# Attention: the mask added by VectorE in the instruction that takes each head's maximum, in place of mask products on TensorE

## The chip, the cores and the metric

One core of a Trainium2 chip runs the whole program. The metric is the time of one execution in microseconds on the device. Three runs of the kernel before took 1208.53, 1209.95 and 1212.96 us; the median is 1209.95 us.

## The reference, cut to what matters

The program is two layers of a mixed model on x of 32 sequences of 128 tokens with 128 features: a gated wavelet, a routed feed-forward part with 32 experts, a recurrence over the tokens, and then a trunk of two transformer layers with local attention. The change lies in the attention of the trunk:

```python
q, k, v = split(shift_token(x) @ wqkv)              # 8 heads of 64
q, k = l2norm(q) * qs, l2norm(k) * ksc
q, k = rotary_xpos(q, k)
sim = einsum('bhwid,bhwjd->bhwij', q * 8.0, look_around(k))
sim = where((i < j) | (i > j + 64) | (j == -1), -finfo.max, sim)
attn = softmax(sim, axis=-1)
x = x + (attn @ look_around(v)) @ wo
x = x + feed_forward(layernorm(shift_token(x)))     # exact GELU gate
```

The window is 64 tokens and a query sees its own and the previous window. With 128 tokens a sequence, that is one 128x128 matrix of scores per head in which the entries with i < j or i > j + 64 are masked.

## The kernel before, in words

The program has four phases: dispatch (wavelet and routing), experts, recurrence, and the trunk (`trunk_phase`, line 994 on). The trunk holds features on partitions (`xl`), and works on a block, which is one sequence (32 a layer, b = 0 to 31), and on a group of four blocks (8 a layer, g = 0 to 7). For a group TensorE projects q, k and v (`project`, `project_v`) into a ring of three PSUM banks. VectorE's `rotate` reads a bank twice (a product with sines into `ut`, one with cosines into `kT` or `qT`), SyncE swaps the halves of heads by DMA from `ut` to `t2`, and GpSimd adds (`add`, line 1111). ScalarE takes squares, TensorE sums them, and a chain of VectorE (`floor`, `correction`, `root`) and ScalarE (logarithm, exponential, square) makes inverse norms. k is scaled by them on VectorE (`scale_k`); q's norms go into `sc8` (a scale per token and head) and are applied later, as the scale of the exponential.

Each block then goes through this chain. `scores(b)` on TensorE fills two of three PSUM banks `p_s`, one for heads 0, 2, 4, 6 (j = 0) and one for heads 1, 3, 5, 7 (j = 1). For each it first multiplies an identity in bf16 by `mask4` (the mask four times side by side, 0 or -1e20), which writes the mask to the bank (line 1269), and then adds the four heads' products (line 1273). `maxima(b)` on VectorE reduces each bank to four negated maxima `nm` (line 1766), and multiplies by `sc8` into `bias` (line 1771). `exps(b, j)` on ScalarE makes the exponentials with that scale and bias and a sum output, 128 columns at a time (line 1542). `invert` on VectorE takes reciprocals of the sums, `divide` on GpSimd multiplies (line 1117), `transpose_p` on TensorE transposes into `p_t` (line 1284), ScalarE copies to `prT`, `output` on TensorE makes `p_o` (line 1300), VectorE copies it (`keep_o`), `out_project` follows (line 1312), and `residual` on VectorE adds to `xl`.

The order on every engine is written out by hand: each engine has a function `slot(s)` that lists, for s modulo 4, what it issues, so that work of block s, of the two blocks behind it and of the next groups is interleaved. VectorE's slot s holds `maxima(s + 1)`, TensorE's holds `scores(s + 2)` and ScalarE's `exps(s + 2, 0)` and `exps(s + 2, 1)`. The engines meet through semaphores of `AttentionSignals` only: `scores(b)` waits until the first half of the exponentials of block b - 1 is done (`a.exp`, half 2b - 2 of a count), since it needs that bank; `maxima(b)` waits for the scores (`a.S`) and for the exponentials of block b - 2; `exps` waits for `bias`; TensorE's claim of a ring bank waits for VectorE's release (`a.rel`).

The feed-forward part of a layer follows its attention (`feed`), and uses the same PSUM banks. Some work of the second layer's group 0 (functions named `early`) is done during the first layer's feed-forward part.

Of the kernel before, what the change touches and what calls it, by code (L numbers as in the profile page):

```python
# [15 lines left out]
ALU, ACT = mybir.AluOpType, mybir.ActivationFunctionType  # L16
X = mybir.AxisListType.X
# [976 lines left out]
def trunk_phase(nc, r, xl, x2T, out):  # L994
# [4 lines left out]
    with ExitStack() as ctx:  # L999
# [9 lines left out]
        sc8 = kit.sb("sc8", [N, 2, 4, 2, 4])  # L1009
        nm, bias = kit.sb("nm", [N, 2, 2, 4]), kit.sb("bias", [N, 2, 2, 4])  # L1010
# [5 lines left out]
        p_s = [kit.ps(f"p_s{i}", [128, 512]) for i in range(3)]  # L1016
# [23 lines left out]
        def half(b, j):  # L1040

            return 2 * b + j

        def last_block(layer, g, w="kq"):

            return max(number[layer][x, g, c] for x in w for c in range(4))
# [5 lines left out]
        def last_norm(layer, g):  # L1052

            return max([item[layer]["rq", g, 0]] + [item[layer]["rk", g, c] for c in range(4)])
# [137 lines left out]
        def _(pe):  # L1192
            def attention(layer):
                a = at[layer]
# [64 lines left out]
                def scores(b):  # L1259
                    if not 0 <= b < B:  # L1260
                        return
                    g, u = divmod(b, 4)
                    if b >= 1:
                        pe.wait_ge(a.exp, half(b, 1) - 2)
                    pe.wait_ge(a.rel, last_norm(layer, g) + 1)
                    pe.wait_ge(a.add, last_block(layer, g, "q") + 1)
                    to = [p_s[half(b, j) % 3] for j in range(2)]
                    for j in range(2):
                        pe.matmul(to[j][:, :], r.ident_h[:, :], r.mask4[:, :], start=True, stop=False, skip_group_check=True)  # L1269
                    for c in range(4):  # L1270
                        for j in range(2):
                            rows, toks = slice(64 * j, 64 * j + 64), slice(128 * u, 128 * u + 128)
                            m = pe.matmul(to[j][:, 128 * c:128 * c + 128], qT[rows, g % 2, c, toks], kT[rows, g % 2, c, toks],  # L1273
                                          start=False, stop=True, skip_group_check=True)
                    m.then_inc(a.S, 1)

                def transpose_p(b, j):
# [38 lines left out]
                def slot(s):  # L1316
                    g, u = divmod(s, 4)
                    if u == 0:
                        output(s - 1)
                        project("q", g + 1, 3)  # L1320
                        scores(s + 2)
                        transpose_p(s, 1)
                        square_sums(g + 1)
                        project_v(g, 3)
                    elif u == 1:
                        project_v(g + 1, 2)
                        project_v(g + 1, 0)
                        output(s - 1)
                        transpose_p(s, 0)
                        scores(s + 2)  # L1330
                        q_norms(g + 1)
                        transpose_p(s, 1)
# [3 lines left out]
                    elif u == 2:  # L1336
                        output(s - 1)
                        k_norms(g + 1, 1)
                        k_norms(g + 1, 2)
                        transpose_p(s, 0)  # L1340
                        project("k", g + 2, 3)
                        project("q", g + 2, 1)
                        project("k", g + 2, 1)
                        scores(s + 2)
                        project("k", g + 2, 0)
                        transpose_p(s, 1)
                        out_project(s - 1)
                        output(s)
                    else:
                        transpose_p(s, 0)  # L1350
                        project("k", g + 2, 2)
                        project("q", g + 2, 0)
                        scores(s + 2)
                        transpose_p(s, 1)
                        project("q", g + 2, 2)
                        project_v(g + 1, 1)
                        transpose_p(s + 1, 0)
# [323 lines left out]
        def _(dve):  # L1681
            def attention(layer):
                a = at[layer]
# [74 lines left out]
                def maxima(b):  # L1758
                    if not 0 <= b < B:
                        return  # L1760
                    g, u = divmod(b, 4)
                    dve.wait_ge(a.S, b + 1)
                    if b >= 2:
                        dve.wait_ge(a.exp, half(b - 2, 1) + 1)
                    for j in range(2):
                        m = dve.tensor_reduce(nm[:, b % 2, j, :], p_s[half(b, j) % 3][:, :].rearrange("p (c n) -> p c n", c=4),  # L1766
                                              X, ALU.max, negate=True)
                    m.then_inc(a.nm, 1)
                    dve.wait_ge(a.nm, b + 1)
                    dve.wait_ge(a.rel, item[layer]["rq", g, 0] + 1)  # L1770
                    dve.tensor_tensor(bias[:, b % 2, :, :], nm[:, b % 2, :, :], sc8[:, g % 2, u, :, :], ALU.mult).then_inc(a.bias, 1)  # L1771

                def invert(b, j):
                    if not 0 <= b < B:
# [27 lines left out]
                def slot(s):  # L1802
                    g, u = divmod(s, 4)
                    if u == 0:
                        invert(s, 0)
                        rotate("k", g + 1, 2)
                        maxima(s + 1)
                        rotate("q", g + 1, 0)
                        invert(s, 1)
                        rotate("q", g + 1, 2)  # L1810
                    elif u == 1:
                        keep_o(s - 2)
                        keep_v(g, 1)
                        maxima(s + 1)
                        rotate("q", g + 1, 3)
                        floor(g + 1)
# [9 lines left out]
                    elif u == 2:  # L1826
                        q_scales(g + 1)
                        maxima(s + 1)
                        residual(s - 3)
                        invert(s, 1)  # L1830
                        scale_k(g + 1, 3)
                        scale_k(g + 1, 0)
                        scale_k(g + 1, 1)
                        scale_k(g + 1, 2)
                        keep_o(s - 1)
                    else:
                        rotate("k", g + 2, 3)
                        rotate("q", g + 2, 1)
                        invert(s, 0)
                        maxima(s + 1)  # L1840
                        invert(s, 1)
                        rotate("k", g + 2, 1)
                        rotate("k", g + 2, 0)
                        keep_o(s - 1)
                        residual(s - 2)
# [165 lines left out]
```

## Time and profile before

The times are the device's; the profile is of one further execution.

| | us |
|---|---|
| median of three runs | 1209.95 |
| lowest, highest | 1208.53, 1212.96 |
| the profiled execution's own time | 1208.22 |
| its span, first to last instruction | 1206.4 |
| busy: TensorE matmul (PE) | 925.8 |
| busy: VectorE (DVE) | 864.9 |
| busy: GpSimd (POOL) | 659.0 |
| busy: ScalarE (ACT) | 606.7 |

Busy time is the time in which an engine has at least one instruction of its own under way. Consecutive instructions of an engine overlap by a few tens of ns, so that the spacing of their starts is shorter than their duration. PEld is TensorE's loading of weights, which runs beside its matmuls. A clock of 1.00 is TensorE's full 2.4 GHz. In the trace a name like `tr_p_s` is the tile `p_s` of the trunk phase; L1766 is line 1766.

### The profile page before, as it was taken

To read this page: it belongs to the slowest core of one execution; us is meant where nothing else is said; L and a number is where in the kernel's file an instruction comes from. 1 tells how busy PE (TensorE), PEld (TensorE's weight loads), DVE (VectorE), ACT (ScalarE), POOL (GpSimd) and SP (SyncE) were. 2 spreads that over 40 slices of the span, in tenths; PEclk is the share of its full clock that TensorE was granted. 3 is DMA by queue.
4 is the path that set the end of the run, shared out by engine and by line. 5 is a ranking of instruction groups with operands and counts; after the bars stand their busy time and mean duration, and the time that the engine had idled before them with its cause. 6 is when DMAs were issued, how large, how long until landed. Compare 5 with 4: busy or idle time off the path is not lost.

```text
span 1206.4 us, 21158 instructions
## 1 busy us (share of the span) xinstructions
PE 925.8 (77%) x5937; PEld 668.8 (55%) x5937; DVE 864.9 (72%) x2061; ACT 606.7 (50%) x1747; POOL 659.0 (55%) x631
## 2 busy tenths in 40 slices
PE   7332310999935666568999999989989999999887
PEld 5100100999924555435777767655557767776654
DVE  6676630677744444358999999579789999996786
ACT  3312200344412222227888888833478888888332
POOL 1577776344367777446666666413156666664110
PEclk9555555799955555579999999999999999999999
DMA  9971111777611111122222222002022222220001
GB/s 268 257 197 51 49 51 44 193 250 248 210 49 53 52 52 52 36 70 71 71 71 71 71 72 71 2 11 60 1 71 71 71 71 72 71 72 1 10 27 35
DMA packets 107435, 100.31 MB, mean 83 GB/s; under 512 B 29666, under 2 KB 78028, under 8 KB 107340
## 3 DMA queue, kind: packets, MB, share of 16 engines
q1 hardware_dynamic: 99004, 82.18, 25.4%
q0 software_dynamic: 8192, 16.76, 4.7%
q8 instruction: 43, 0.70, 0.2%
q14 instruction: 52, 0.43, 0.1%
q10 hardware_dynamic: 144, 0.25, 0.1%
HBM read 33.94 MB, written 31.65 MB: 54 GB/s over the span
## 4 chain that ended last, share of the span: by engine, by line
PE 40%; DVE 7%; issue 5%; ACT 2%; POOL 2%; SPq 1%; DMA 0%; DVEq 0%; POOLq 0%
PE tr_p_s L1273 5%; PE tr_p_t L1284 5%; PE tr_ring L1312 4%; PE tr_p_o L1300 4%; PE tr_ring L1215 3%; PE tr_p_o L1452 2%; PE tr_ring L1218 2%; PE tr_p_s L1269 2%; PE tr_ring L1216 2%; PE tr_ring L1256 1%; SPq L1069 1%; PE tr_ring L1237 1%; DVE tr_kT L1923 1%; PE tr_ring L1226 1%; DVE tr_stats L1883 1%
## 5 line engine op out<-in xcount | busy, mean ns | idle before, releaser
L1542 ACT ACTIVATE tr_pr<-tr_p_s,tr_bias,tr_sc 128x128 f32<-128x128 f32 x512 | 227.0, 458 | 12.7 <-DVE tr_bias L1771 12.4
L1117 POOL TENSOR_TENSOR tr_pr<-tr_pr,tr_rinv 128x512 f32<-128x512 f32 x128 | 132.5, 1041 | 114.0 <-DVE tr_rinv L1779 113.9
L301 POOL DMA_INDIRECT xbuf<-ds_x1tok,ds_dest x128 | 130.3, 1018 | 74.7 <-issue 40.0
L786 POOL DMA_INDIRECT rc_rows<-obuf,r_ix x128 | 125.5, 980 | 48.6 <-issue 38.7
L894 ACT ACTIVATE rc_hr<-rc_p_w,r_bias 128x32 f32<-128x32 f32 x128 | 36.7, 287 | 142.2 <-PE rc_p_w L877 142.2
L1111 POOL TENSOR_TENSOR tr_kT<-tr_kT,tr_t 128x512 f32<-128x512 f32 x64 | 81.6, 1276 | 45.8 <-DMA tr_t<-tr_ut 43.6
L1542 ACT ACTIVATION_READ_ACCUMULATOR tr_pr<-tr_p_s,tr_bias,tr_sc 128x1 f32 x512 | 105.6, 206 | 0.0
L1698 DVE TENSOR_TENSOR tr_ut<-tr_ring,r_tab 128x512 f32<-128x512 f32 x128 | 87.5, 684 | 19.8 <-ACT tr_sq L1503 16.1
L1553 ACT ACTIVATE tr_prT<-tr_p_t 128x512 f32<-128x512 f32 x128 | 77.1, 602 | 45.9 <-PE tr_p_t L1284 45.5
L1111 POOL TENSOR_TENSOR tr_qT<-tr_qT,tr_t 128x512 f32<-128x512 f32 x64 | 87.5, 1377 | 21.7 <-DMA tr_t<-tr_ut 20.3
L1766 DVE TENSOR_REDUCE tr_nm<-tr_p_s 128x4 f32<-128x512 f32 x128 | 81.9, 680 | 22.7 <-PE tr_p_s L1273 22.5
L1503 ACT ACTIVATE tr_sq<-tr_ring 128x512 f32<-128x512 f32 x128 | 76.4, 599 | 36.6 <-PE tr_ring L1218 31.7
L877 PE MATMUL rc_p_w<-rc_hr,r_Wh 128*128 128x32 f32 x254 | 71.2, 374 | 24.7 <-ACT rc_hr L894 24.7
L1284 PE MATMUL tr_p_t<-r_cst,tr_pr 128*128 128x128 f32 x512 | 81.5, 282 | 4.9 <-ACT tr_prT L1553 3.5
L877 PEld LDWEIGHTS rc_p_w<-rc_hr,r_Wh 128*128 128x128 f32 x254 | 66.3, 321 | 33.5 <-ACT rc_hr L894 33.5
L1273 PEld LDWEIGHTS tr_p_s<-tr_kT,tr_qT 64*128 64x128 f32 x1024 | 62.5, 188 | 27.5 <-issue 27.5
L1171 POOL TENSOR_TENSOR tr_rs<-tr_vs,tr_minus_half 128x4 f32<-128x4 f32 x16 | 16.2, 1014 | 111.5 <-DVE tr_vs L1891 111.5
L1273 PE MATMUL tr_p_s<-tr_kT,tr_qT 64*128 64x128 f32 x1024 | 74.7, 286 | 0.0
L1300 PE MATMUL tr_p_o<-tr_prT,tr_vt 128*64 128x128 f32 x1024 | 70.0, 279 | 1.4 <-ACT tr_prT L1553 1.4
L1284 PEld LDWEIGHTS tr_p_t<-r_cst,tr_pr 128*128 128x128 f32 x512 | 56.5, 140 | 25.2 <-issue 12.1
L1215 PE MATMUL tr_ring<-tr_hh,r_wqkv_high 128*128 128x512 f32 x128 | 60.3, 471 | 11.7 <-DVE tr_kT L1700 4.1
L1300 PEld LDWEIGHTS tr_p_o<-tr_prT,tr_vt 128*64 128x64 f32 x1024 | 54.6, 137 | 21.3 <-issue 17.1
(225 smaller groups left out, 2376.0 us busy)
## 6 DMA issues: line engine op xcount, KB each, us to landing
tr_t<-tr_ut SPq DMA_DIRECT2D x512, 64.0 KB, 2.0
xbuf<-ds_zero SPq DMA_DIRECT2D x5, 2048.0 KB, 17.5
ex_xe<-xbuf SPq DMA_DIRECT2D x32, 320.0 KB, 3.1
obuf<-ex_oe SPq DMA_DIRECT2D x32, 320.0 KB, 2.3
ex_we<-in_L_ffn_w SPq DMA_DIRECT2D x96, 64.0 KB, 2.5
ds_xtok<-in_x SPq DMA_DIRECT2D x4, 512.0 KB, 6.1
xbuf<-ds_x1tok,ds_dest POOLq DMA_INDIRECT x128
r_xc<-in_x SPq DMA_DIRECT2D x4, 512.0 KB
```

The lines of the kernel that those rows point to most:

```text
L301: pool.indirect_dma_start(xbuf, bass.IndirectOffsetOnAxis(ap=dest[:, b, k:k + 1], axis=0), x1tok[:, b, :], None, bounds_check=SLOTS - 1, o ...
L786: pool.indirect_dma_start(rows[:, u, k, :], None, obuf, bass.IndirectOffsetOnAxis(ap=r.ix[:, c, k:k + 1], axis=0)).then_inc(s_g[u], 16)
L877: pe.matmul(p_w[u % 2][:, B * t:B * t + B], Wh[:, :], prev, start=False, stop=True, skip_group_check=True).then_inc(s_mm, 1)
L1111: pool.tensor_tensor(to, to, t2[:, n % HOPS, :], ALU.add).then_inc(a.add, 1)
L1117: pool.tensor_tensor(pr[:, b % 2, j, :, :], pr[:, b % 2, j, :, :], rinv[:, b % 2, j, :, None].to_broadcast([N, 4, N]), ALU.mult).then_inc( ...
L1215: pe.matmul(to[:, :], r.wqkv_high[:, layer, q:q + 128], high, start=True, stop=False)
L1273: m = pe.matmul(to[j][:, 128 * c:128 * c + 128], qT[rows, g % 2, c, toks], kT[rows, g % 2, c, toks], start=False, stop=True, skip_group_ch ...
L1284: t = pe.transpose(p_t[:, 128 * c:128 * c + 128], pr[:, b % 2, j, c, :], ident)
L1300: m = pe.matmul(p_o[64 * j:64 * j + 64, 128 * c:128 * c + 128], vt[:, g % 2, u, DH * h:DH * h + DH], prT[:, j, c, :], start=True, stop=Tru ...
L1542: e = act.activation(pr[:, b % 2, j, c, :], p_s[half(b, j) % 3][:, 128 * c:128 * c + 128], ACT.Exp, scale=sc8[:, g % 2, u, j, c:c + 1], bi ...
L1698: dve.tensor_tensor(ut[:, n % HOPS, :].rearrange("p (b n) -> p b n", b=4), src, r.tab[:, layer, t + 1, None, :].to_broadcast([128, 4, N]), ...
L1766: m = dve.tensor_reduce(nm[:, b % 2, j, :], p_s[half(b, j) % 3][:, :].rearrange("p (c n) -> p c n", c=4), X, ALU.max, negate=True)
```

## The change

The two mask products of a block are left out of `scores`, and the score products start their region of the bank instead of adding to it. In `maxima` the two reductions over a whole bank are replaced by eight `tensor_tensor_reduce`, one per head: each adds the mask (the first 128 columns of `mask4`, bf16) to the head's 128 columns in place in PSUM, and gives the maximum of the sum, starting from -3e38. The maxima are no longer negated, so `bias` is now made by a three-operand instruction with a factor of -1.

```diff
@@ scores
                     to = [p_s[half(b, j) % 3] for j in range(2)]
-                    for j in range(2):
-                        pe.matmul(to[j][:, :], r.ident_h[:, :], r.mask4[:, :], start=True, stop=False, skip_group_check=True)
                     for c in range(4):
                         for j in range(2):
                             rows, toks = slice(64 * j, 64 * j + 64), slice(128 * u, 128 * u + 128)
                             m = pe.matmul(to[j][:, 128 * c:128 * c + 128], qT[rows, g % 2, c, toks], kT[rows, g % 2, c, toks],
-                                          start=False, stop=True, skip_group_check=True)
+                                          start=True, stop=True, skip_group_check=True)
                     m.then_inc(a.S, 1)
@@ maxima
                     for j in range(2):
-                        m = dve.tensor_reduce(nm[:, b % 2, j, :], p_s[half(b, j) % 3][:, :].rearrange("p (c n) -> p c n", c=4),
-                                              X, ALU.max, negate=True)
+                        for c in range(4):
+                            part = p_s[half(b, j) % 3][:, 128 * c:128 * c + 128]
+                            m = dve.tensor_tensor_reduce(part, part, r.mask4[:, 0:128], 1.0, -3.0e38, ALU.add, ALU.max,
+                                                         nm[:, b % 2, j, c:c + 1])
                     m.then_inc(a.nm, 1)
                     dve.wait_ge(a.nm, b + 1)
                     dve.wait_ge(a.rel, item[layer]["rq", g, 0] + 1)
-                    dve.tensor_tensor(bias[:, b % 2, :, :], nm[:, b % 2, :, :], sc8[:, g % 2, u, :, :], ALU.mult).then_inc(a.bias, 1)
+                    dve.scalar_tensor_tensor(out=bias[:, b % 2, :, :], in0=nm[:, b % 2, :, :], scalar=-1.0,
+                                             in1=sc8[:, g % 2, u, :, :], op0=ALU.mult, op1=ALU.mult).then_inc(a.bias, 1)
```

## Rows read from the trace of the kernel before

**Rows 1.** The page: busy time, share of the span and instructions of each engine.

```profile
PE 925.8 (77%) x5937; PEld 668.8 (55%) x5937; DVE 864.9 (72%) x2061; ACT 606.7 (50%) x1747; POOL 659.0 (55%) x631
```

**Rows 2.** Windows of one group: us, each engine's busy us, TensorE's granted clock, DMA.

```profile
655.89:687.22 31.33, 31.27 (x251) 22.23 (x250) 29.25 (x57) 26.15 (x85) 21.02 (x19) 1.00 0.28 69
...
990.69:1021.84 31.15, 30.83 (x248) 21.99 (x247) 28.60 (x56) 26.14 (x85) 21.02 (x19) 1.00 0.29 70
```

**Rows 3.** Waits of VectorE, 593 to 750 us: total, times, longest.

```profile
DVE tr_nm L1766 <- PE tr_p_s L1273: 4.6, 10, 0.7
DVE tr_nw L1726 <- ACT tr_r0s L1524: 3.4, 5, 0.7
DVE tr_ut L1698 <- ACT tr_sq L1503: 2.9, 10, 0.4
```

**Rows 4.** Timeline of TensorE, one block: start, us, instruction.

```profile
642.16 0.60 PE L1269 MATMUL tr_p_s<-r_mask,r_ident_h 128*128 128x512 bf16 x2
642.69 1.16 PE L1273 MATMUL tr_p_s<-tr_kT,tr_qT 64*128 64x128 f32 x16
```

**Rows 5.** Instructions of four lines: ns min/median/max, first and last start.

```profile
L1766 DVE TENSOR_REDUCE tr_nm<-tr_p_s x128: 657/680/693, 545.3 to 1110.6; 128x4 f32<-128x512 f32 x128
...
L1883 DVE BATCH_NORM_STATS2 tr_stats<-tr_ring x64: 278/281/301, 785.5 to 1184.8; 128x6 f32<-128x128 f32 x64
...
L1897 DVE TENSOR_SCALAR tr_kT<-tr_ring,tr_mv,tr_rs x64: 396/402/411, 788.2 to 1188.3; 128x128 f32<-128x128 f32 x64
...
L1771 DVE TENSOR_TENSOR tr_bias<-tr_nm,tr_sc x64: 166/168/1251, 546.6 to 1111.4; 128x8 f32<-128x8 f32 x64
```

**Rows 6.** Timeline of VectorE, from three stretches.

```profile
643.90 1.29 DVE L1766 TENSOR_REDUCE tr_nm<-tr_p_s 128x4 f32<-128x512 f32 x2 [0.32 <-PE tr_p_s L1273]
645.23 0.17 DVE L1771 TENSOR_TENSOR tr_bias<-tr_nm,tr_sc 128x8 f32<-128x8 f32 x1
...
645.94 0.68 DVE L1700 TENSOR_TENSOR tr_qT<-tr_ring,r_tab 128x512 f32<-128x512 f32 x1
646.54 0.17 DVE L1779 RECIPROCAL tr_rinv<-tr_sums 128x4 f32<-128x4 f32 x1
646.62 0.66 DVE L1698 TENSOR_TENSOR tr_ut<-tr_ring,r_tab 128x512 f32<-128x512 f32 x1
...
785.52 0.89 DVE L1883 BATCH_NORM_STATS2 tr_stats<-tr_ring 128x6 f32<-128x128 f32 x4
...
788.20 1.37 DVE L1897 TENSOR_SCALAR tr_kT<-tr_ring,tr_mv,tr_rs 128x128 f32<-128x128 f32 x4 [1.16 <-POOL tr_rs L1171]
...
803.02 0.75 DVE L1912 SCALAR_TENSOR_TENSOR tr_pr<-tr_p_s,r_b1l,tr_vt 128x512 f32<-128x512 f32 x1
803.68 0.37 DVE L1888 BATCH_NORM_AGGREGATE tr_mv<-tr_stats 128x2 f32<-128x6 f32 x4
```

**Rows 7.** Timeline of ScalarE, exponentials of one half.

```profile
646.11 0.46 ACT L1542 ACTIVATE tr_pr<-tr_p_s,tr_bias,tr_sc 128x128 f32<-128x128 f32 x1
646.45 0.21 ACT L1542 ACTIVATION_READ_ACCUMULATOR tr_pr<-tr_p_s,tr_bias,tr_sc 128x1 f32 x1
646.54 0.46 ACT L1542 ACTIVATE tr_pr<-tr_p_s,tr_bias,tr_sc 128x128 f32<-128x128 f32 x1
```

**Rows 8.** Chain that ended last, tail of the first layer: start, us, what.

```profile
763.99 0.43 PE tr_p_s L1269 x2
...
765.56 0.04 DVE tr_nm L1766
...
767.09 1.65 ACT tr_pr L1542 x7
...
769.01 0.61 PE tr_p_s L1269 x2
```

**Rows 9.** Windows beside the steady stretch.

```profile
540.00:560.00 20.00, 17.27 (x107) 10.33 (x106) 16.34 (x29) 13.97 (x48) 8.47 (x7) 0.89 0.35 84
...
785.00:803.00 18.00, 14.86 (x80) 10.84 (x80) 13.10 (x42) 6.64 (x10) 2.06 (x2) 1.00 0.00 0
```

## The prediction

> **What bounds the kernel now.** I read the engine totals first, then the timeline by line to find the stage that the diff touches, then busy time by windows inside it. The maxima of both attention layers lie between 545 and 1111 us of the span [rows 5], with the feed-forward part of the first layer between them. TensorE and VectorE are the two engines with most work [rows 1]. Inside attention the work repeats once in four blocks (a block is one sequence of 128 tokens, all eight heads); I cut the windows at the start of one instruction that occurs once a group, `root`. A group takes 31.2 us (two of nine windows are shown); TensorE is busy 30.8 to 31.3 us of it, VectorE 28.6 to 29.3 (mean 28.8), ScalarE 26.1, GpSimd 21.0 [rows 2]. So TensorE sets the pace, and VectorE has only about 2.4 us of room in a group. The waits of VectorE in five groups say what that room is: 4.6 us for score products, 3.4 us for `r0s` of ScalarE, 2.9 us for squares [rows 3]. The first goes if TensorE is early. The second (0.63 to 0.7 us once a group) is a chain that VectorE itself starts and cannot outrun. Twelve groups (48 of the 64 blocks of both layers) run like this; the other 16 blocks are the lead-in and the tail of each layer, where VectorE has less beside and a block takes 5 us or a little more, from one pair of mask products to the next [rows 8].
>
> **Removed from TensorE.** Two mask products a block, 128 in all. From the start of the first to the start of the score products is 0.53 us [rows 4], and the chain of waits charges them 0.43 to 0.61 us [rows 8]; I take 0.50 us a block. TensorE's need falls from 31.2 to 31.2 - 4 x 0.5 = 29.2 us a group. The score products themselves keep their number and shape; only the start flag changes, which I cost at nothing: the same 16 matmuls move the same data.
>
> **Removed from VectorE.** Two reductions a block over 128x512. They run back to back and end in a wait for themselves; from 643.90 the pair takes 1.29 us, the bias instruction follows at 645.23, and the two would be 0.60 us each by their spacing [rows 6]. The wait for the last result stays, so 1.20 us a block goes.
>
> **Added to VectorE.** Eight `tensor_tensor_reduce` a block over 128x128, 512 in all, each reading PSUM and a bf16 mask, writing PSUM back, and giving a maximum through an accumulator output. No row shows this operation on VectorE, so I build it from neighbours, counting start to start and not durations, since neighbours overlap. A 128x128 statistics instruction on PSUM comes every (0.89 - 0.28)/3 = 0.20 us; that is the floor. The 512-column products come every 0.60 us, the three-operand form with a scalar every 0.66 us: 0.06 us more, so 0.26 us for the main part [rows 5, 6]. The accumulator output is the second term. On ScalarE each of the 512 activations with a sum output is followed by a row of its own, ACTIVATION_READ_ACCUMULATOR, which delays the next by 0.09 us [rows 7]; a small VectorE instruction is followed by the next after 0.08 us [rows 6]. I take 0.08. Sum: t = 0.34 us each, 8 x 0.34 = 2.72 us a block. Bounds: 0.20 us if the read of the accumulator hides wholly under the main part; 0.49 us if the main part costs as much as the 128x128 form with two pointer scalars, (1.37 - 0.40)/3 = 0.32 us, and the read a whole small instruction of 0.17 us [rows 5, 6]. I stay at 0.34, near the rows of the three-operand form, since the scalars here are immediates.
>
> The Trainium skill, VectorE: DVE Perf Modes, section "Two Vector instructions with no wait between them", says that an op that also writes out its accumulator is two instructions, a main one and an accumulator read; by that the "one instruction" of the change is sixteen a block. No row here shows it on VectorE; ScalarE's rows agree in kind. The Trainium skill, Vector Engine (DVE) Microarchitecture Reference, section "Measured stream behaviour on trn2", gives a fixed cost of about 75 ns an instruction and 1.04 ns a column: an estimate from it is 133 + 75 + 75 = 283 ns for the pair, and the sum below would come to about 1250 us instead.
>
> The bias instruction changes from two to three operands on 8 columns. Its median is 168 ns and its longest 1251 ns [rows 5]; I add 0.03 us (bounds 0 and 0.06, the surcharge of the three-operand form). VectorE's load per block grows by A = 2.72 - 1.20 + 0.03 = 1.55 us.
>
> **What lies beside what.** In a steady group VectorE would need 28.8 + 4 x 1.55 = 35.0 us, plus the 0.63 us that it must wait for `r0s`: 35.6 us, against 29.2 for TensorE. VectorE becomes the bound and the whole gain of TensorE is lost under it. Group: 35.6 - 31.2 = +4.4 us; twelve groups: +53 us. ScalarE waits for the bias of both halves, then come four exponentials of 0.43 us each [rows 7]; scores of the next block wait for the first four of them. This loop (scores 1.1 to 1.2 [rows 4], maxima and bias 2.9, exponentials 1.8, hand-overs 0.2, about 6.0 us) is shorter than the 8.9 us that a block would then take, so it does not bind in the steady part. Behind the longer maxima on VectorE's queue stand the rotations that free TensorE's ring of three banks and start the swap DMAs; they all come later by the same amount, which is the same VectorE time, counted once.
>
> In the lead-in and the tail the loop does bind: in the tail VectorE's maxima follow the scores, the exponentials follow the bias that VectorE makes of them, the next mask products follow the fourth exponential [rows 8]. There a block changes by 1.55 - 0.50 = +1.05 us, 16 blocks: +17 us. The feed-forward stages, experts and recurrence have none of the changed instructions: nothing.
>
> Sum: 53 + 17 = +70 us on the profiled execution's 1208.2 us (span 1206.4, 1.8 us around it), 1278 us. The median of the runs shown is 1210, 1.7 us higher: 1280 us is my number.
>
> **Rivals.** In general the change is 12 x (4A - 1.8) + 16 x (A - 0.5), with A = 8t - 1.17 and a group never below TensorE's 29.2 us.
>
> 1. Accumulator and main part stand one behind the other in full, t = 0.49: A = 2.75, +110 +36, about 1356 us. For it: VectorE's rows with pointer scalars are far above the floor. Against: ScalarE's pair overlaps.
> 2. The instruction is at its floor, t = 0.20: A = 0.43, VectorE needs 28.8 + 1.7 + 0.6 = 31.1 us a group, as long as before, the tail as before: about 1210 us, no change.
> 3. The other side: TensorE sets the pace all through, because the reduction instruction is at the floor and VectorE's waits for TensorE and ScalarE (8.0 us of 10.9 in five groups) and the bias instructions that run far over their median shrink together when TensorE is early. Its place is the steady group, its price up to 4 x 0.5 = 2.0 us a group, 24 us, and 1 us at the ends: 1185 us. It decides once A is under about 0.1 us, that is t under 0.16 us; the floor of 0.20 in the rows speaks against it. A part of the gain (over 6 us) needs A under 0.32, t under 0.19 us.
> 4. VectorE as the bound leaves TensorE at 29.2 of 35.6 us, 82%, and its granted clock falls to the lower level. For it: a lead-in window has TensorE busy 86% and a clock of 0.89. Against: a window at 83% has 1.00 [rows 9]. If in six groups half of TensorE's work ran at the lower of its two levels (1.2 instead of 2.4 GHz), it would need 29.2 x 1.5 = 44 us there, 8.2 us over my 35.6: +49 us, about 1330 us.
>
> Chances: forecast (t from 0.26 to 0.42) 0.74; rival 1 0.12; rival 2 0.06; rival 3 0.04; rival 4 0.04. At t = 0.26 the formula gives 1210 + 22 + 7 = 1239, at 0.42 1210 + 84 + 27 = 1321; 8 in 10 lies from 1236 to 1332 us. A measurement of this kernel can tell 0.5% (6 us) from no change. Faster by over that: rival 3, 0.04. Within: half of rival 2 and 0.01 of the low edge of the forecast's case, 0.04. Slower: 0.92.
>
> **What the profile of after would show.** Right: 512 rows of the new instruction of about 0.3 us, beside 512 accumulator rows on VectorE, spaced 0.34 us as a pair; VectorE at 97% or more in the steady windows and TensorE near 82%; groups of 35.6 us; no VectorE wait for score products in the steady part; TensorE waiting for rotations and `rr`. Wrong: a spacing of the new instruction under 0.26 or over 0.42 us; groups with both TensorE and VectorE idle for over 2 us (then a hand-over, not VectorE's load, sets the pace); a granted clock below 1.00 in steady windows; or a stage outside attention whose length moves.

## The result, and the profile after

The changed kernel takes 1249.2 us (median; before 1209.6 us in the same set). The ratio is 1.0304, 95% interval 1.0275 to 1.0333: slower by 3.0%, 39 us where 70 us were forecast. A second measurement of the same two kernels gave 1.0294 (1.0245 to 1.0343). The profiled execution took 1252.8 us against 1208.2 us before, so its 44.6 us are 5 us more than the medians differ. One execution of e12_eleven (below), of 2848.6 us against 1273.9 to 1275.4 us in its three others, is left out of the times.

From the page of the changed kernel, its busy times, then the chain that ended last by engine (shares of the span), then the new instruction's groups (busy us, mean ns of one, idle time before):

```profile
PE 929.0 (74%) x5809; PEld 673.4 (54%) x5809; DVE 915.4 (73%) x2957; ACT 606.6 (48%) x1747; POOL 658.3 (53%) x631
...
DVE 26%; PE 13%; issue 11%; ACT 6%; POOL 1%; SPq 1%; DVEq 0%; DMA 0%; POOLq 0%; ACTq 0%
...
L1766 DVE CUSTOM_DVE_ANT_0 tr_p_s<-tr_p_s,r_mask 128x128 f32<-128x128 f32 x512 | 129.8, 325 | 10.5 <-PE tr_p_s L1271 10.5
...
L1766 DVE DVE_READ_ACCUMULATOR2_ANT tr_nm<- 128x1 f32 x512 | 71.8, 140 | 0.0
```

Against [rows 1], VectorE is busy 50 us longer. TensorE is busy no less (929.0 against 925.8 us) although it has 128 matmuls fewer. The chain of the kernel before was mostly TensorE; now VectorE has twice TensorE's share. The same line of the kernel before:

```profile
PE 40%; DVE 7%; issue 5%; ACT 2%; POOL 2%; SPq 1%; DMA 0%; DVEq 0%; POOLq 0%
```

In the changed kernel's page the new operation stands as two rows, one for the main part and one for reading the accumulator, 512 times each. Three groups of the changed kernel (us; busy us of PE, PEld, DVE, ACT, POOL; granted clock; DMA):

```profile
632.16:665.30 33.14, 30.49 (x242) 21.34 (x243) 31.77 (x112) 26.13 (x86) 20.98 (x19) 1.00 0.27 65
...
731.60:765.83 34.23, 31.80 (x242) 22.68 (x244) 31.86 (x113) 25.71 (x85) 21.00 (x19) 0.95 0.26 63
...
987.62:1021.85 34.23, 31.82 (x242) 22.69 (x244) 31.83 (x113) 26.23 (x86) 20.96 (x19) 0.95 0.26 62
```

Against 31.2 us in [rows 2], an undisturbed group takes 33.14 us, of which VectorE is busy 31.77 and TensorE 30.5: they have changed places. Five others take 34.2 to 34.3 us with the same VectorE work, and in them the granted clock has a mean of 0.95. With the first full group of each layer (33.3 us at 0.95, 34.05 us at 0.90; the same two took 30.2 us before), seven of the twelve group windows are under 1.00; before none was. What VectorE waits for in four undisturbed groups, and then what TensorE waits for (total us, times, longest):

```profile
DVE tr_nw L1724 <- ACT tr_r0s L1522: 2.8, 4, 0.7
DVE tr_ut L1696 <- ACT tr_sq L1501: 1.4, 4, 0.3
```

```profile
PE tr_ring L1247 <- DVE tr_rr L1734: 3.0, 4, 0.8
PE tr_ring L1215 <- DVE tr_qT L1698: 2.7, 4, 0.7
PE tr_ring L1226 <- DVE tr_qT L1698: 2.0, 4, 0.5
```

VectorE's wait for score products of [rows 3] is gone. `r0s` and the squares stay. TensorE, which waited for almost nothing in a steady group, now waits for VectorE's rotations and for `rr` (and 0.8 us in the four groups for `scale_k`). VectorE's maxima of one block in the timeline, where [rows 6] had one pair of 1.29 us:

```profile
644.90 0.27 DVE L1766 CUSTOM_DVE_ANT_0 tr_p_s<-tr_p_s,r_mask 128x128 f32<-128x128 f32 x1
645.09 0.14 DVE L1766 DVE_READ_ACCUMULATOR2_ANT tr_nm<- 128x1 f32 x1
645.09 0.33 DVE L1766 CUSTOM_DVE_ANT_0 tr_p_s<-tr_p_s,r_mask 128x128 f32<-128x128 f32 x1
645.34 0.14 DVE L1766 DVE_READ_ACCUMULATOR2_ANT tr_nm<- 128x1 f32 x1
645.34 0.33 DVE L1766 CUSTOM_DVE_ANT_0 tr_p_s<-tr_p_s,r_mask 128x128 f32<-128x128 f32 x1
...
647.01 0.17 DVE L1771 SCALAR_TENSOR_TENSOR tr_bias<-tr_nm,tr_sc 128x8 f32<-128x8 f32 x1
```

The new instruction comes every 0.249 us (645.09 to 645.34), not every 0.34 us. From its first start to the bias instruction it is 2.11 us; before it was 645.23 - 643.90 = 1.33 us. A block costs VectorE 0.78 us more, not 1.55.

Inside one of the 34.2 us groups (us, PE busy, granted clock, DMA):

```profile
736.00:741.00 5.00, 4.43 (x30) 0.89 0.01 3
741.00:746.00 5.00, 5.00 (x29) 0.77 0.11 26
746.00:751.00 5.00, 5.00 (x39) 1.00 0.44 107
```

TensorE is granted 0.89 and 0.77 here, that is, some stretch at its lower level, and it is busy without a pause in the second window. In this group VectorE then waits 1.4 us for squares, where it waits 0.34 us in an undisturbed one: that is 1.0 of the 1.1 us.

```profile
DVE tr_ut L1696 <- ACT tr_sq L1501: 1.4, 1, 1.4
```

### The profile page after: what moved, and what is told of

It reads as the page before. It is cut to its first block, busy times and chain, and to the rows that moved or that the text cites. A ratio compares the mean times of both kernels' runs of the same rounds, so it can differ in the third digit from the quotient of the medians.

```text
span 1251.0 us, 21798 instructions
## 1 busy us (share of the span) xinstructions
PE 929.0 (74%) x5809; PEld 673.4 (54%) x5809; DVE 915.4 (73%) x2957; ACT 606.6 (48%) x1747; POOL 658.3 (53%) x631
## 4 chain that ended last, share of the span: by engine, by line
DVE 26%; PE 13%; issue 11%; ACT 6%; POOL 1%; SPq 1%; DVEq 0%; DMA 0%; POOLq 0%; ACTq 0%
DVE tr_p_s L1766 7%; DVE tr_nm L1766 3%; DVE tr_ut L1696 3%; ACT tr_pr L1540 2%; PE tr_p_o L1450 2%; DVE tr_kT L1698 2%; PE tr_p_s L1271 2%; DVE xl L1791 1%; DVE tr_oT L1801 1%; PE tr_p_t L1282 1%; DVE tr_qT L1698 1%; DVE tr_vt L1707 1%; SPq L1069 1%; PE tr_ring L1215 1%; DVE tr_kT L1924 1%
## 5 line engine op out<-in xcount | busy, mean ns | idle before, releaser
L1766 DVE CUSTOM_DVE_ANT_0 tr_p_s<-tr_p_s,r_mask 128x128 f32<-128x128 f32 x512 | 129.8, 325 | 10.5 <-PE tr_p_s L1271 10.5
L1282 PE MATMUL tr_p_t<-r_cst,tr_pr 128*128 128x128 f32 x512 | 86.5, 294 | 6.4 <-ACT tr_prT L1551 4.5
L1271 PE MATMUL tr_p_s<-tr_kT,tr_qT 64*128 64x128 f32 x1024 | 78.5, 295 | 5.8 <-ACT tr_pr L1540 5.7
L1215 PE MATMUL tr_ring<-tr_hh,r_wqkv_high 128*128 128x512 f32 x128 | 64.3, 503 | 23.4 <-DVE tr_qT L1698 11.4
L1271 PEld LDWEIGHTS tr_p_s<-tr_kT,tr_qT 64*128 64x128 f32 x1024 | 66.0, 197 | 26.4 <-issue 12.6
L1282 PEld LDWEIGHTS tr_p_t<-r_cst,tr_pr 128*128 128x128 f32 x512 | 58.6, 146 | 30.4 <-issue 17.4
L1766 DVE DVE_READ_ACCUMULATOR2_ANT tr_nm<- 128x1 f32 x512 | 71.8, 140 | 0.0
```

The lines of the kernel that those rows point to most:

```text
L1215: pe.matmul(to[:, :], r.wqkv_high[:, layer, q:q + 128], high, start=True, stop=False)
L1282: t = pe.transpose(p_t[:, 128 * c:128 * c + 128], pr[:, b % 2, j, c, :], ident)
L1766: m = dve.tensor_tensor_reduce(part, part, r.mask4[:, 0:128], 1.0, -3.0e38, ALU.add, ALU.max, nm[:, b % 2, j, c:c + 1])
```

## The experiments

Two theories at first. *Load*: VectorE's work sets the steady pace, so each us that it works or waits in a group costs one. *Hand-over*: the longer chain from scores over maxima and exponentials to the next scores sets it. A third, *clock*, came from the windows above. All ratios are to the kernel before on the same chip. The edits are shown shortened; `...` stands for what is left out.

### Each half alone

```diff
  # e1_pe_only, from before: mask products out, reductions as they were
- for j in range(2): pe.matmul(to[j], ident_h, mask4, start=True, stop=False)
  # e2_dve_only, from after: mask products back in
+ for j in range(2): pe.matmul(to[j], ident_h, mask4, start=True, stop=False)
- ... start=True, stop=True        # score products
+ ... start=False, stop=True
```

> The mask products are left out and the reductions stay as before, so the mask is not applied at all. Load theory (in the changed kernel VectorE's load sets the steady pace): what TensorE gives back shows only here. TensorE needs 29.2 us a group, VectorE 28.8 us and about 1 us of waits, so groups of about 29.9 us instead of 31.2 and about 0.5 us less a block at the ends: 1210 - 16 - 8 = about 1186 us (1178 to 1196). Rival (the mask products were hidden beside other work): 1210 us. Clock theory (a TensorE that idles some 8% falls to its lower level now and then): some windows under 1.00 and groups of 31 us among them, about 1195 to 1200 us.

Measured: 0.9884 (0.9825 to 0.9943), 1196.3 us. Groups of 30.0 to 30.9 us:

```profile
649.35:679.31 29.96, 29.22 (x240) 21.38 (x240) 28.62 (x57) 25.89 (x85) 21.05 (x19) 1.00 0.28 68
...
977.65:1008.58 30.93, 29.71 (x242) 21.43 (x244) 29.41 (x57) 26.06 (x86) 20.99 (x19) 1.00 0.29 70
```

The gain from TensorE is real but only 14 us: with 29.2 to 29.7 us of work it meets VectorE, which is busy 28.6 to 29.5 us and waits 1.3 to 1.5 us. The expected 24 us left that wait too small, and VectorE's bias instruction took longer than before (see "One copy moved into the wait"). All windows of the steady part have a clock of 1.00.

> The mask products stay and the eight new instructions a block are added in place of the reductions (the mask is added twice, which changes no weight). Load theory: groups of 33.1 us as in the changed kernel's undisturbed groups, TensorE at 31 of 33, hence clock 1.00 everywhere, so no groups of 34.2; ends 0.78 us a block: 1210 + 23 + 12 = 1245 us, no slower than the changed kernel although it has 128 products more. Clock theory off (the dips have nothing to do with TensorE's idle time): groups of 34.2 remain, 1255 us or more. Hand-over rival (the chain scores, maxima, bias, exponentials sets the pace of every block): the products lengthen it by 0.5 us a block, groups of 35.1 us, about 1275 us.

Measured: 1.0345 (1.0276 to 1.0413), 1253.8 us.

```profile
633.01:666.40 33.39, 31.57 (x245) 21.95 (x248) 31.86 (x112) 26.31 (x86) 20.97 (x19) 1.00 0.27 65
...
1023.09:1057.91 34.82, 33.18 (x245) 23.29 (x248) 32.06 (x113) 26.23 (x86) 20.95 (x19) 0.95 0.26 62
```

Undisturbed groups take 33.4 us, near the 33.1 expected of the load and far from the 35.1 of the hand-over. But the dips are still there, in five of twelve windows, although TensorE is busy 31.6 of 33.4 us. So the expectation that they go with TensorE's idle share was wrong, and the 1245 us were missed by 9.

The tails of the layers, where blocks follow each other without other work, show the hand-over by itself. Starts of the score products in the first layer's last blocks, from the timelines:

| kernel | TensorE a block | VectorE a block | from block to block |
|---|---|---|---|
| before | 0 | 0 | 5.20, 5.19 us |
| e1_pe_only | -0.5 | 0 | 4.77, 4.74 us |
| e3_noacc (below) | -0.5 | +0.39 | 5.06, 5.06 us |
| e4_half (below) | -0.25 | +0.39 | 5.38, 5.39 us |
| after | -0.5 | +0.78 | 5.46, 5.47 us |
| e2_dve_only | 0 | +0.78 | 6.01, 6.00 us |

The two columns add: 5.2 + 0.78 = 6.0, less 0.5 = 5.5. There the chain is the bound, as forecast.

### What the accumulator costs

```diff
  # e3_noacc, from after; nm is set to 0 once
- tensor_tensor_reduce(part, part, mask4[:, 0:128], 1.0, -3.0e38, ALU.add, ALU.max, nm[...])
+ tensor_tensor_reduce(part, part, mask4[:, 0:128], 1.0, -3.0e38, ALU.add, ALU.max, None)
```

> The changed kernel with its new instructions giving no accumulator output: they add the mask in place and no maximum is formed, the bias is zero. If the accumulator read has a price of its own, the spacing falls from 0.249 to about 0.20 us, 0.39 us a block: groups 33.1 - 1.6 = 31.6 us, total 1249 - 19 - 6 = about 1224 us. Rival (the read hides under the main part and 0.249 is the main part's own): spacing 0.249, 1249 us.

Measured: 1.0043 (1.0012 to 1.0073), 1216.0 us. VectorE's timeline of one block's eight instructions and the bias:

```profile
645.69 1.68 DVE L1766 CUSTOM_DVE_ANT_0 tr_p_s<-tr_p_s,r_mask 128x128 f32<-128x128 f32 x8
647.40 0.17 DVE L1770 SCALAR_TENSOR_TENSOR tr_bias<-tr_nm,tr_sc 128x8 f32<-128x8 f32 x1
```

With one instruction's mean duration of 0.29 us, (1.68 - 0.29)/7 = 0.199 us each: the same floor as the statistics instruction of [rows 6]. The accumulator's price is thus 0.05 us an instruction, 0.40 us a block, 25 us in all; 33 us went. Of the dips one window of twelve (0.90) is left; that the other 8 us went with them fits, but was not tested by itself.

### Half of it

```diff
  # e4_half, from after: bank j = 0 as before, bank j = 1 as after
+ pe.matmul(to[0], ident_h, mask4, start=True, stop=False)
+ if j == 0: m = dve.tensor_reduce(nm[:, b % 2, 0, :], p_s[...], X, ALU.max)
+ else:      # four new instructions
```

> Half the change: the bank of j = 0 gets its mask from TensorE and its maxima from one reduction, the bank of j = 1 has four of the new instructions. Load theory: VectorE +0.39 us a block, TensorE -0.25 us; VectorE 28.8 + 1.6 + 1.0 to 1.4 of waits = 31.4 to 31.8 us a group against 31.2, ends +0.14 us a block: 1210 + 5 + 2 = about 1217 us (1210 to 1224). Rival (cost is linear in the number of new instructions): halfway between before and after, 1230 us.

Measured: 1.0075 (1.0045 to 1.0105), 1220.6 us.

```profile
591.27:622.25 30.98, 29.81 (x240) 21.85 (x244) 29.61 (x85) 26.11 (x86) 21.03 (x19) 1.00 0.28 68
...
653.21:684.51 31.30, 29.91 (x240) 21.86 (x244) 29.95 (x84) 26.06 (x86) 21.07 (x19) 1.00 0.28 69
```

Eleven of the twelve groups take 30.9 to 31.6 us, about as before; one (897.59 to 931.94) takes 34.35 us at a granted clock of 0.85, where before it was 30.2 us. The cost is not linear: VectorE had room for nearly all of the first half, and the second half costs 28 us. The load theory said 1217. The profiled execution was the fastest of ten (1213.6 us), so the trace shows 4 us less than the median has.

### One instruction a bank

```diff
  # e5_wide, from after
- for c in range(4): tensor_tensor_reduce(part_c, part_c, mask4[:, 0:128], ..., nm[:, b % 2, j, c:c + 1])
+ tensor_tensor_reduce(p_s[...], p_s[...], mask4[:, :], 1.0, -3.0e38, ALU.add, ALU.max, nm[:, b % 2, j, 0:1])
- in0=nm[:, b % 2, :, :]
+ in0=nm[:, b % 2, :, 0:1].to_broadcast([N, 2, 4])
```

> The changed kernel with one new instruction a bank over 512 columns in place of four over 128: it adds the mask to four heads and gives one maximum for all four, which serves each head as its shift (a softmax is the same under any shift). Load theory with a fixed part per instruction: eight at 0.249 us are 8 x (0.116 + 0.133), so two are 2 x (0.116 + 0.533) = 1.30 us, A = +0.10 us a block. VectorE 28.8 + 0.4 + 1.3 of waits = 30.5 us a group, ends -0.4 us a block: 1210 - 8 - 6 = about 1196 us (1188 to 1203). Rival (the cost lies in the columns, in reading and writing PSUM or in the mask operand, not in the number of instructions): no better than the changed kernel, about 1245 us.

Measured: 0.9900 (0.9869 to 0.9930), 1200.6 us: faster than before and 48 us under the changed kernel.

```profile
642.55 0.69 DVE L1765 CUSTOM_DVE_ANT_0 tr_p_s<-tr_p_s,r_mask 128x512 f32<-128x512 f32 x1
643.16 0.14 DVE L1765 DVE_READ_ACCUMULATOR2_ANT tr_nm<- 128x1 f32 x1
643.16 0.73 DVE L1765 CUSTOM_DVE_ANT_0 tr_p_s<-tr_p_s,r_mask 128x512 f32<-128x512 f32 x1
643.81 0.14 DVE L1765 DVE_READ_ACCUMULATOR2_ANT tr_nm<- 128x1 f32 x1
643.98 0.22 DVE L1770 SCALAR_TENSOR_TENSOR tr_bias<-tr_nm,tr_sc 128x8 f32<-128x8 f32 x1
```

```profile
654.77:685.73 30.96, 29.70 (x242) 21.43 (x244) 29.60 (x65) 26.10 (x86) 21.02 (x19) 1.00 0.29 70
```

Two at 0.61 to 0.65 us take 1.43 us to the bias, against 1.33 before and 2.11 after: A = 0.10 us, as expected. So moving the mask to VectorE and off TensorE can pay; cutting it into 128 columns is what lost. It is not quite the same result: this form gives one maximum for four heads. The shared shift should leave the softmax as it is as long as the maxima of four heads lie within the exponent's range of each other.

### One copy moved into the wait

```diff
  # e6_keepv_first, from after, VectorE's slot u == 1; e11_wide_keepv the same from e5_wide
+ keep_v(g + 1, 0)
  correction(g + 1)
  root(g + 1)
  invert(s + 1, 0)
- keep_v(g + 1, 0)
```

> The changed kernel with one copy of v (0.60 us) moved on VectorE from behind correction and root to ahead of them, into the 0.70 us in which VectorE waits for r0s. Load theory (each us that VectorE is busy or waits in a group is on the path): groups 33.1 - 0.6 = 32.5 us, total 7 us less than the changed kernel, about 1242 us. Rival (the pace is set by a hand-over elsewhere): no change, 1249 us. Clock theory: TensorE waits less for rr, which comes earlier, and fewer windows under 1.00 follow; a gain over 10 us would be that.

Measured: 1.0138 (1.0108 to 1.0168), 1227.7 us, 21 us under the changed kernel where 7 were expected.

```profile
655.88:688.05 32.17, 30.09 (x242) 21.33 (x244) 31.25 (x112) 26.12 (x86) 20.97 (x19) 1.00 0.27 66
```

All steady groups take 32.2 us and all ten have a clock of 1.00 (one of 0.95 remains in a lead-in). Of the 0.95 us a group, VectorE's idle time gave 1.37 - 0.92 = 0.45. The other half is in its busy time, in the bias instruction: first the changed kernel's row, then this one's, both over 20 blocks.

```profile
L1771 DVE SCALAR_TENSOR_TENSOR tr_bias<-tr_nm,tr_sc 128x8 f32<-128x8 f32 x20 | 6.4, 319 | 0.7
```

```profile
L1771 DVE SCALAR_TENSOR_TENSOR tr_bias<-tr_nm,tr_sc 128x8 f32<-128x8 f32 x20 | 3.3, 167 | 0.7
```

Its mean falls from 319 to 167 ns, 0.6 us a group. One bias a group took 0.77 us instead of 0.17. In the changed kernel's timeline:

```profile
670.05 1.05 POOL L1117 TENSOR_TENSOR tr_pr<-tr_pr,tr_rinv 128x512 f32<-128x512 f32 x1
...
670.34 0.77 DVE L1771 SCALAR_TENSOR_TENSOR tr_bias<-tr_nm,tr_sc 128x8 f32<-128x8 f32 x1
```

The bias instruction ends at 671.11, just behind the GpSimd instruction (670.05 + 1.05 = 671.10) that was under way when it started. Both its inputs lie in SBUF. This is no single case: all 17 bias instructions over 0.2 us in this trace, and all 23 in that of the kernel before, end 0.02 to 0.03 us behind a GpSimd instruction that ran when they started. The move shifted them in time against GpSimd. Over 20 blocks the mean is 348 ns in the kernel before, 458 in e1_pe_only, 472 in e5_wide and 319 in the changed kernel, so a part of what TensorE gave back in e1_pe_only and e5_wide (0.4 to 0.5 us a group) went there.

Twelve groups give 11 us. The other 10 us lie in the dips, of which six fewer groups have one (about 1.1 us each), and at the ends; they were not separated.

> The wide form and the moved copy together. Load theory: VectorE 30.5 - 0.6 = 29.9 us a group, TensorE 29.2 us: 1196 - 7 = about 1189 us, under both kernels. Rival (TensorE's order sets the pace again once VectorE is near it): 1196 us as without the move.

Measured: 0.9890 (0.9860 to 0.9921), 1197.7 us. The load theory had said 1189. The interval overlaps that of e5_wide: the move brings nothing that can be told once VectorE (29.2 to 30.4 us with 0.9 of waits) and TensorE (29.3 to 29.8) are both near the pace of 30.1 to 31.3.

### The forecast's load, and two controls

```diff
  # e12_eleven, from after, ahead of the four instructions of j == 1
+ for c in range(3):
+     tensor_tensor_reduce(junk[:, c, :], p_s[...][:, 128 * c:128 * c + 128], mask4[:, 0:128], ..., junk_nm[:, c:c + 1])
```

> The changed kernel with three more of the new instructions a block (11 in all, results of the three unused, written to SBUF), so that VectorE's load is that of the forecast: A = 0.78 + 3 x 0.249 = 1.53 us a block. The forecast's formula, with its 0.63 us of waits a group, gives 1210 + 52 + 16 = 1278 us; with the 1.3 to 1.4 us of waits that the changed kernel shows, groups of 36.3 us and 1287 us. Clock theory (the more TensorE idles, the more windows under 1.00): TensorE is then busy some 83% of a group; half of the groups 1 us longer, 1293 us, and if the clock falls for good 1330 us.

Measured: 1.0510 (1.0453 to 1.0568), 1275.1 us.

```profile
672.71:707.64 34.93, 30.74 (x242) 21.37 (x244) 33.56 (x136) 26.08 (x86) 20.94 (x19) 1.00 0.26 62
```

```profile
659.68 0.28 DVE L1767 CUSTOM_DVE_ANT_0 tr_junk<-tr_p_s,r_mask 128x128 bf16<-128x128 f32 x1
659.89 0.08 DVE L1767 DVE_READ_ACCUMULATOR2_ANT tr_junk_nm<- 128x1 f32 x1
659.89 0.28 DVE L1767 CUSTOM_DVE_ANT_0 tr_junk<-tr_p_s,r_mask 128x128 bf16<-128x128 f32 x1
```

The three extra instructions write to SBUF and come every 0.21 us, with an accumulator row of 0.08 instead of 0.14 us; so they add 0.63 us a block to 0.78, 1.41 us. For that the forecast's formula gives 12 x (5.64 - 1.8) + 16 x 0.91 = 61 us, 1271 us. That 1271 lies near 1275 is in part chance: VectorE's busy time a group rose by 1.8 us (31.77 to 33.56), not by 4 x 0.63 = 2.5, mostly because no bias instruction is long in these groups (mean 169 ns against 319, 0.6 us a group), and its waits are 1.4 us where the formula has 0.63. The group grew by 1.8 us too (33.14 to 34.93): the group is longer by what VectorE is busy longer, and not by the 2.5 us by which the chain of its four blocks grew, and the three results are used by nobody. This is the plainest evidence for the load theory. With the true waits 1287 us had been expected; the lighter load explains most of that miss. TensorE is busy 30.7 of 34.9 us, and four windows are under 1.00, not more than with eight instructions: the clock does not fall for good.

> The kernel before with the copy of v moved into VectorE's wait for r0s, as the control of that move. Load theory: TensorE is the bound there (31.2 us of 31.2), so VectorE's 0.6 us a group brings nothing: 1210 us. Rival (the move helps by handing inverse norms or ring banks over sooner or later): 1203 us or 1217 us.

Measured: 1.0013 (0.9985 to 1.0042), 1212.0 us, no change.

```profile
990.49:1021.72 31.23, 30.84 (x246) 22.11 (x249) 29.15 (x57) 26.17 (x85) 21.05 (x19) 1.00 0.29 70
```

The move that gave 21 us with VectorE as the bound (e6_keepv_first) gives nothing here, as the load theory says. As a control it is weaker than it looks: VectorE's wait for `r0s` went, but its bias instruction grew from a mean of 348 to 504 ns, 0.6 us a group, so VectorE got little free time by it.

> The changed kernel itself, once more beside these two, for the number of windows with a clock under 1.00 and the groups over 34 us: if they come from the program, as many as in its first trace (six groups of 34.0 to 34.3 us), about 1249 us; if they come from the chip's state, none, and about 1242 us.

Measured: 1.0294, 1248.6 us. Two neighbouring groups:

```profile
629.90:664.01 34.11, 31.80 (x242) 22.64 (x244) 31.92 (x113) 26.18 (x86) 20.96 (x19) 0.95 0.26 63
664.01:697.15 33.14, 30.49 (x242) 21.33 (x244) 31.77 (x112) 26.10 (x86) 20.96 (x19) 1.00 0.27 65
```

Five windows are under 1.00 (seven in the first trace), and partly at other groups: the group from 630 us has one here and had none in the first trace (632 us), and the group from 730 us has none (33.13 us, 1.00) where the one from 731.60 us above has. So the program makes dips likely and not one place in it. What sets one off is open: the share of time that TensorE is busy does not order the kernels (e2_dve_only at 95% has five windows under 1.00, e6_keepv_first at 93.5% one).

## Why the prediction was right or wrong

**VectorE becomes the bound: right.** Undisturbed groups follow VectorE's busy time plus 1.4 us of waits (0.9 with the copy moved) in the kernels with the new instruction, and three more instructions lengthen a group by what they add to that busy time (e12_eleven).

**The price of one instruction: mis-sized, 0.34 forecast, 0.249 measured.** Two pieces were wrong. The main part got 0.06 us for a three-operand form and needed none: 0.199 us, the floor that the forecast had read from the statistics rows. The accumulator read delays the next by 0.05 us, not 0.08. With A = 0.78 the forecast's formula gives 12 x (3.12 - 1.8) + 16 x 0.28 = 20 us, 1230 us. So at the true price the forecast's own working lands below its range of 1236 to 1332 us; that the measured 1249 lies in it is luck. That the operation is two instructions was right; the Trainium skill, VectorE: DVE Perf Modes, section "Two Vector instructions with no wait between them", says it, and the 512 + 512 rows agree. The estimate of 283 ns from the Trainium skill, Vector Engine (DVE) Microarchitecture Reference, section "Measured stream behaviour on trn2", was also too high against 249 ns; that its sum, 1250 us, meets the result is an accident, since the 19 us between 1230 and 1249 have other causes.

**VectorE's waits in a group: mis-sized, 0.63 forecast, 1.37 measured.** The forecast kept the wait for `r0s` and let the one for squares go (0.35 us stayed); the rest are gaps of 0.1 us or less. e1_pe_only shows the same 1.3 to 1.5 us without any new instruction. Price: 0.74 x 12 = 9 us.

**The ends: right in kind.** The table of tails confirms -0.5 and +0.78 a block. But the stretches outside the twelve groups grew by 13 us in the trace, where 16 x 0.28 = 4.5 follow from that; the dips of the clock lie there too (0.80 and 0.86 behind 771 us, 0.74 and 0.57 behind 1130 us), and how much of the 9 us is theirs was not separated. Two parts of it can be told: the first layer's feed-forward part, from its first to its last statistics instruction, took 73.9 us instead of 72.2 in both traces of the changed kernel, over a stretch where the clock fell (0.72 from 806 to 811 us, below), and 1.4 us lie ahead of the first maxima, where the second trace (after_again) is 1.1 us under the kernel before. That leaves 5 to 6 us in both.

```profile
806.00:811.00 5.00, 3.48 (x19) 0.72 0.01 2
```

**Rival 4, the clock: given 0.04 and expected at 1.00 in steady windows; it came in a small form.** About 1.1 us in each of five to seven groups, 5 to 7 us, beside what it costs at the ends. The forecast priced it as a lasting fall; its real form is a short one that VectorE, now the bound, cannot make up.

The trace's 44.6 us are therefore: twelve groups at 33.14 instead of a mean of 31.1 us, 25 us (the formula's 16 and the 9 of the waits); dips in them, 7 us; outside them, 13 us. A price that was too high by 0.77 us a block and waits and dips that were left out offset each other in part. In e12_eleven, with 1.41 of the 1.55 us a block that were forecast, the time of 1275 us is near the 1280 forecast by the same kind of offset (longer waits, shorter bias instructions).

**The bias instruction: one more term.** The forecast took VectorE's 28.8 us a group as fixed and added 0.03 us a block for the third operand. But in the kernel before, the four bias instructions of a group already took 0.4 to 1.2 us more than 0.17 us each, and that part of VectorE's load changes when the schedule shifts against GpSimd.

**The forecast's own signs.** Three of the four that it named as wrong came: a spacing under 0.26 us (0.249), a granted clock below 1.00 in steady windows, and a stage outside attention that moved, by the 1.7 us above. VectorE is at 96%, not 97% or more, and TensorE at 92%, not 82%. Groups with both engines idle for over 2 us did not come, and the missing wait for score products, the 512 + 512 rows and TensorE's waits for rotations and `rr` came as said.

**Rivals 1 to 3** fell: no pair of 0.49 us, and at the floor of 0.20 us (e3_noacc) the time is 1.0043 of before, as rival 2 said of that price (no change). Two slips in their working change nothing: by the forecast's formula a gain of 6 us needs A under 0.37 and not 0.32 us, and the wait for squares, left out of rival 3's 8.0 of 10.9 us, is one for ScalarE too.

## What to carry to other kernels

Before work is moved from the bound engine to the next one, compare the room there (here 2.4 us a group, of which 1.4 us were waits that did not go) with what arrives; half the change nearly fitted and the whole did not. Look also at which instructions of that engine run far over their median, and what ends them: their excess is not a fixed load. An instruction count is part of the change: the sum over 512 columns with one maximum, instead of 4 x 128 with four, turned 3% slower into 1% faster. In the kernel before, a mask on VectorE with one shift for four heads is the version to take (e5_wide or e11_wide_keepv, 1198 to 1201 us).

## What the runs showed of the hardware

- A VectorE add-and-maximum over 128 columns in PSUM is issued every 0.199 us without an accumulator output, every 0.249 us with it when the result goes back to PSUM, and every 0.21 us with it when the result goes to SBUF as bf16. Over 512 columns it is 0.61 to 0.65 us.
- A VectorE instruction on 8 columns with both inputs in SBUF took 0.17 us in most places and 0.77 us (up to 1.25 us, [rows 5]) in others. Each one over 0.2 us ended 0.02 to 0.03 us behind a GpSimd instruction that was under way when it started (17 of 17 in the changed kernel, 23 of 23 in the kernel before).
- TensorE's granted clock dropped for a few us at a time (means of 0.89 and 0.77 in two neighbouring windows of 5 us, TensorE busy 4.43 us of the first) in several kernels whose pace VectorE sets, in no fixed group, and in none of the twelve groups of the kernel before.
